# Narrow expert matmuls in separate 32-column groups, and one 128-row product in place of two

## What was changed

The stationary operand of the four output expert matmuls of an f tile was a 128-column slice of `oa_now`, of which 32 columns were of use to the image; it becomes the 32 columns themselves, and each of the four (image k, part hs) writes 32 rows of `low_ps` of its own. They are issued for tiles f and f + 1 together, ahead of `down(f)` for even f. The 24 input matmuls alternate between the two images, whose outputs lie in different 32-row groups. The high and low sums of `low_ps` that were added up in PSUM now stand in separate rows, so `low_o` holds for each image 128 rows: high of both sums (two groups), the low part of the first, and a copy of the high part of the first. `ob_dram` holds eight copies, six high and two low, so that one matmul of 128 rows makes the last product of an image, where two were added before. ScalarE gets two more small copies in a pair, and each of its two old ones has 64 rows in place of 32.

```diff
@@
 RING = 8
 LAG = 6
 PARTS = ((0, 0), (0, 1), (1, 0))
+OB_COPIES = 8
+OB_HIGH = 6
 
 
 RY = (T - 1) / D
...
@@
         ia_dram = nc.dram_tensor("ia_dram", (E, 128, KT * 4 * R), f16).ap()
         ib_dram = nc.dram_tensor("ib_dram", (E, 2, 2, R, F), f16).ap()
         oa_dram = nc.dram_tensor("oa_dram", (E, 128, FT * 2 * R), f16).ap()
-        ob_dram = nc.dram_tensor("ob_dram", (E, 4, R, 2 * D), f16).ap()
+        ob_dram = nc.dram_tensor("ob_dram", (E, OB_COPIES, R, D), f16).ap()
         frac_dram = nc.dram_tensor("frac_dram", (B, 2 * Q), fp32).ap()
         offs_dram = nc.dram_tensor("offs_dram", (B, Q), i32).ap()
         mask_dram = nc.dram_tensor("mask_dram", (3, T, T), fp32).ap()
...
@@
         ewiaT = ia_now.rearrange("p (k t s c) -> p k t s c", k=2, t=KT, s=2)
         ewibT = ib_now
         ewoaT = oa_now[:, 0:2 * N_OA].rearrange("p (k t c) -> p k t c", k=2, t=FT)
-        ewobT = ob_now.rearrange("p (s d) -> p s d", s=2)
+        ewobT = ob_now.rearrange("p (k d) -> p k d", k=2)
         unread = experts[:, cuts_now[-1]:cuts_now[-1] + 8 * D].bitcast(fp32).rearrange("p (k n d) -> p k n d", k=2, n=2)
         aw1 = sb("aw1", [128, KT, A])
         ab1c = sb("ab1c", [A, 1])
...
@@
             def publish_outputs():
 
                 sp.dma_start(oa_dram.rearrange("e p n -> p e n"), oa_all.rearrange("p (e n) -> p e n", e=E)).then_inc(experts_out, 16)
-                for c in range(4):
-                    for e in range(E):
-                        sp.dma_start(ob_dram[e, c], ob_all[e * R:(e + 1) * R, :]).then_inc(experts_out, 16)
-                sp.wait_ge(experts_out, 16 * (1 + 4 * E))
+                for c in range(OB_COPIES):
+                    part = slice(0, D) if c < OB_HIGH else slice(D, 2 * D)
+                    rows = bass.AP(ob_dram.tensor, c * R * D, [[OB_COPIES * R * D, E], [D, R], [1, D]])
+                    sp.dma_start(rows, ob_all[:, part]).then_inc(experts_out, 16)
+                sp.wait_ge(experts_out, 16 * (1 + OB_COPIES))
 
             def pick_expert(n):
                 return bass.ds(sp.value_load(expert_row[0:1, bass.ds(n, 1)], min_val=0, max_val=E - 1), 1)
...
@@
                     v.scalar_tensor_tensor(x2[:, 1 - q, k, :], down_ps[k][:, :], PS_DOWN, xs[:, 1 - q, k, :],
                                            ALU.mult, ALU.add).then_inc(x2_ready, 1)
 
-                def low_part(out, ps, high_ready, ready):
+                def low_i_part():
 
                     for k in range(2):
                         cols = slice(k * T, (k + 1) * T)
-                        high, low = (out[k * 64 + n * 32:k * 64 + (n + 1) * 32, cols] for n in range(2))
-                        dve.wait_ge(high_ready, i * 2 + (k + 1))
-                        v.scalar_tensor_tensor(low, ps[k * 64:k * 64 + 32, cols], ALPHA / W_UP, high,
-                                               ALU.mult, ALU.subtract).then_inc(ready, 1)
+                        high, low = (low_i[k * 64 + n * 32:k * 64 + (n + 1) * 32, cols] for n in range(2))
+                        dve.wait_ge(low_i_hi, i * 2 + (k + 1))
+                        v.scalar_tensor_tensor(low, mid_ps[k * 64:k * 64 + 32, cols], ALPHA / W_UP, high,
+                                               ALU.mult, ALU.subtract).then_inc(low_i_ready, 1)
+
+                def low_o_part():
+
+                    for k in range(2):
+                        cols = slice(k * T, (k + 1) * T)
+                        dve.wait_ge(low_o_hi, i * 2 + (k + 1))
+                        v.scalar_tensor_tensor(low_o[64:96, cols], low_ps[k * 64:k * 64 + 32, cols], ALPHA / W_UP,
+                                               low_o[0:32, cols], ALU.mult, ALU.subtract).then_inc(low_o_ready, 1)
 
                 def hidden_low(g):
 
...
@@
                 if ahead:
                     products(0, 0, 0, 16, w + 1)
                 if ffn:
-                    low_part(low_o, low_ps, low_o_hi, low_o_ready)
+                    low_o_part()
 
             for i in range(-1, NP + 2):
                 body(i, i % 2)
...
@@
                                  ACT.Copy).then_inc(lang_ready, 1)
                     act.wait_ge(act_chain, 1)
 
-                def project(out, ps, filled, ready):
-
-                    act.wait_ge(filled, i + 1)
+                def project_in():
+
+                    act.wait_ge(low_i_ps, i + 1)
                     for k in range(2):
                         rows, cols = slice(k * 64, k * 64 + 32), slice(k * T, (k + 1) * T)
-                        s.activation(out[rows, cols], ps[rows, cols], ACT.Copy, scale=ALPHA / W_UP).then_inc(ready, 1)
+                        s.activation(low_i[rows, cols], mid_ps[rows, cols], ACT.Copy, scale=ALPHA / W_UP).then_inc(low_i_hi, 1)
+
+                def project_out():
+
+                    act.wait_ge(low_o_ps, i + 1)
+                    for k in range(2):
+                        cols = slice(k * T, (k + 1) * T)
+                        s.activation(low_o[0:64, cols], low_ps[k * 64:(k + 1) * 64, cols], ACT.Copy,
+                                     scale=ALPHA / W_UP).then_inc(low_o_hi, 1)
+                    for k in range(2):
+                        cols = slice(k * T, (k + 1) * T)
+                        act.wait_ge(low_o_hi, i * 2 + (k + 1))
+                        s.activation(low_o[96:128, cols], low_o[0:32, cols], ACT.Copy).then_inc(low_o_copied, 1)
 
                 if ffn:
-                    project(low_i, mid_ps, low_i_ps, low_i_hi)
+                    project_in()
 
                 hats = {}
                 if warp and not (isinstance(i, int) and i == -1):
...
@@
                 if tail:
                     moments(1)
                 if ffn:
-                    project(low_o, low_ps, low_o_ps, low_o_hi)
+                    project_out()
 
             for i in range(-1, NP + 2):
                 body(i, i % 2)
...
@@
 
                     for k in range(2):
                         pe.wait_ge(low_o_ready, c * 2 + (k + 1))
+                        pe.wait_ge(low_o_copied, c * 2 + (k + 1))
                         if k == 0:
                             pe.wait_ge(expert_ob_in, c * 32 + 32)
-                        for ws in range(2):
-                            last = t.matmul(down_ps[k][:, :], low_o[:, images(k)], ewobT[:, ws, :],
-                                            start=False, stop=(ws == 1))
-                        last.then_inc(ffn_done, 1)
+                        t.matmul(down_ps[k][:, :], low_o[:, images(k)], ewobT[:, k, :],
+                                 start=False, stop=True).then_inc(ffn_done, 1)
 
                 def down(f):
 
...
@@
                     if f == 0:
                         ge(pe, x2_ready, i * 2)
                         pe.wait_ge(expert_oa_in, i * 32 + 32)
-                    first, end = (f == 0), (f == FT - 1)
-
-
-                    for k in range(2):
-                        at = (k * FT + f) * 2 * R - k * 64
-                        for hs in range(2):
-                            low = t.matmul(low_ps[:, images(k)], oa_now[:, at:at + 128], hidden_parts[:, hs, f % RING, k * T:(k + 1) * T],
-                                           start=(first and k + hs == 0), stop=(end and k + hs == 2))
-                    if end:
-                        low.then_inc(low_o_ps, 1)
+                    first = (f == 0)
+                    if f % 2 == 0:
+                        for g in (f, f + 1):
+                            for k, hs in itertools.product(range(2), range(2)):
+                                at = (k * FT + g) * 2 * R
+                                rows = slice(k * 64 + hs * 32, k * 64 + hs * 32 + 32)
+                                low = t.matmul(low_ps[rows, images(k)], oa_now[:, at:at + 2 * R],
+                                               hidden_parts[:, hs, g % RING, k * T:(k + 1) * T],
+                                               start=(g == 0), stop=(g == FT - 1))
+                        if g == FT - 1:
+                            low.then_inc(low_o_ps, 1)
                     for k in range(2):
                         for n, (hs, ws) in enumerate(PARTS):
                             last = t.matmul(down_ps[k][:, :], hidden_parts[:, hs, f % RING, k * T:(k + 1) * T], woT[:, ws, f, :],
...
@@
                     pe.wait_ge(x1T_ready, i * 2 + 2)
                     pe.wait_ge(expert_i_in, i * 64 + 64)
                     ge(pe, h_ready, c * 2)
-                    for k in range(2):
-                        for m in range(KT):
-                            for n, (ws, xs_) in enumerate(PARTS):
+                    for m in range(KT):
+                        for n, (ws, xs_) in enumerate(PARTS):
+                            for k in range(2):
                                 last = t.matmul(mid_ps[k * 64:k * 64 + 2 * R, images(k)], ewiaT[:, k, m, ws, :], x1T[:, xs_, m, k * T:(k + 1) * T],
                                                 start=(m + n == 0), stop=(m == KT - 1 and n == 2))
```

(6 more changed lines are left out.)

## What the kernel has to compute

```python
x = x + _L0_cond_ref(x, fside_Bx2_0, condB_angle)            # warp
# _L1_cond_ref(x, ids, wi, wo, common_wi_a, ..., experts_wo_b), with B, S, D, F = 64, 128, 512, 2048
def _expert_lora(x, expert_ids, Wa, Wb):
    low = jnp.einsum('bsd,brd->bsr', x, Wa[expert_ids])
    return ALPHA * jnp.einsum('bsr,bor->bso', low, Wb[expert_ids])
hidden_i = jnp.einsum('bsd,fd->bsf', x, wi)
hidden_i += ALPHA * (x @ common_wi_a.T) @ common_wi_b.T
hidden_i += _expert_lora(x, expert_ids, experts_wi_a, experts_wi_b)
hidden_i = jax.nn.relu(hidden_i)
hidden_o = jnp.einsum('bsf,df->bsd', hidden_i, wo)
hidden_o += ALPHA * (hidden_i @ common_wo_a.T) @ common_wo_b.T
hidden_o += _expert_lora(hidden_i, expert_ids, experts_wo_a, experts_wo_b)
x = x + hidden_o
x = x + _L2_cond_ref(...)                                    # pooled attention
x = x + _L3_cond_ref(...)                                    # adapter, layer norm
```

## Where the time went without the edit

| | |
|---|---|
| time before, median of three runs | 2117.67 us (2115.66 to 2120.25) |
| span of the profiled execution | 2140.8 us |
| granted TensorE clock, mean over the span | 0.984 |
| TensorE matmul busy | 1998.4 us (93%), 15230 matmuls |
| VectorE busy | 1912.5 us (89%) |
| ScalarE busy | 981.5 us (46%) |
| GpSimd busy | 1018.6 us (48%) |
| shares of the chain that ended last | TensorE 84%, VectorE 10% |

### Profiler output for the unedited kernel

How to read it: one execution, slowest core, us unless ns; L and a number is a source line. 1 busy time by engine, 2 the same in 40 slices (tenths; PEclk the granted TensorE clock), 3 DMA queues, 4 the chain that set the end, 5 groups by cost and what they waited for, 6 DMA issues and landing times.

```text
span 2140.8 us, 52085 instructions
## 1 busy us (share of the span) xinstructions
PE 1998.4 (93%) x15230; PEld 1427.3 (67%) x15230; DVE 1912.5 (89%) x6474; ACT 981.5 (46%) x2612; POOL 1018.6 (48%) x1066
## 2 busy tenths in 40 slices
PE   4559999999999999999999999999999999999996
PEld 2346667776676777667667777766776776667773
DVE  8888999899899989899999999999999999999942
ACT  2433444454444444444444445444444454445432
POOL 5324554454365536436545555565545554555201
PEclk9779999999999999999999999999999999999998
DMA  9965555665566656555655665565556555654322
GB/s 217 242 174 126 125 138 144 144 158 140 127 141 143 144 135 161 145 131 130 151 136 135 163 151 141 135 141 141 143 137 165 143 139 120 152 140 120 96 78 69
DMA packets 336149, 302.98 MB, mean 142 GB/s; under 512 B 187010, under 2 KB 255692, under 8 KB 335482
## 3 DMA queue, kind: packets, MB, share of 16 engines
q1 hardware_dynamic: 290074, 184.03, 35.2%
q0 software_dynamic: 42624, 109.35, 21.8%
q10 hardware_dynamic: 3168, 6.29, 1.0%
HBM read 273.71 MB, written 65.70 MB: 159 GB/s over the span
## 4 chain that ended last, share of the span: by engine, by line
PE 84%; DVE 10%; issue 4%; DVEq 1%; another core or an unknown queue 0%; DMA 0%; ACT 0%; SPq 0%; POOL 0%; ACTq 0%; POOLq 0%
PE bank L1374 29%; PE bank L1412 28%; PE bank L1406 5%; PE bank L1230 4%; DVE work L883 3%; PE bank L1306 3%; PE bank L1381 2%; PE bank L1349 2%; PE bank L1359 2%; PE bank L1332 2%; PE bank L1423 2%; PE bank L1390 1%; DVE work L897 1%; DVE work L901 1%; PE bank L1314 1%
## 5 line engine op out<-in xcount | busy, mean ns | idle before, releaser
L607 POOL DMA_INDIRECT work<-strips,gather_now x512 | 736.2, 1438 | 159.0 <-issue 136.4
L1374 PE MATMUL bank<-x1T,wiT 128*128 128x256 f16 x6144 | 753.6, 273 | 13.9 <-issue 13.0
L1412 PE MATMUL bank<-woT,hidden_parts 128*128 128x512 f16 x3072 | 747.4, 379 | 0.0
L1374 PEld LDWEIGHTS bank<-x1T,wiT 128*128 128x128 f16 x6144 | 597.4, 98 | 149.9 <-issue 56.3
L883 DVE TENSOR_TENSOR work<-work 128x72 f32<-128x72 f32 x4096 | 681.6, 283 | 11.7 <-issue 3.5
L1199 ACT ACTIVATE hidden<-bank 128x256 f32<-128x256 f32 x512 | 196.5, 384 | 669.9 <-PE bank L1381 365.1
L1412 PEld LDWEIGHTS bank<-woT,hidden_parts 128*128 128x128 f16 x3072 | 279.4, 98 | 242.2 <-issue 1.1
L603 POOL TENSOR_TENSOR gather_now<-group_now,no_offset 128x8 int32<-128x8 int32 x64 | 40.8, 637 | 705.2 <-DVE work L883 693.5
L1406 PE MATMUL bank<-hidden_parts,experts 128*128 128x128 f16 x2048 | 198.1, 219 | 0.0
L1201 ACT ACTIVATE hidden_parts<-bank 128x256 f16<-128x256 f32 x512 | 195.4, 382 | 0.0
L947 DVE TENSOR_TENSOR hidden_parts<-hidden,hidden_parts 128x512 f16<-128x512 f32 x256 | 177.3, 692 | 17.9 <-ACT hidden_parts L1201 12.6
(11 more groups left out here) (201 smaller groups left out, 2431.9 us busy)
## 6 DMA issues: line engine op xcount, KB each, us to landing
strips<-in_x_dram SPq DMA_DIRECT2D x64, 532.0 KB
lw<-in_L_cond_W_dram SPq DMA_DIRECT2D x128, 256.0 KB, 3.0
xs<-in_x_dram SPq DMA_DIRECT2D x64, 256.0 KB, 4.0
experts<-ib_dram SPq DMA_DIRECT2D x64, 256.0 KB
gamma_b<-in_L_cond_gamma_dram SPq DMA_DIRECT2D x64, 256.0 KB, 4.5
x<-in_L_cond_beta_dram POOLq DMA_DIRECT2D x64, 256.0 KB, 5.7
out_dram<-y SPq DMA_DIRECT2D x64, 256.0 KB, 2.1
work<-strips,gather_now POOLq DMA_INDIRECT x512
```

The lines of the kernel that those rows point to most:

```text
L607: g.indirect_dma_start(out=win[:, k, gi, :], out_offset=None, in_=first_half if isinstance(a, int) and a == 0 else flat, in_offset=bass.In ...
L1374: t.matmul(b[:, 0:2 * T], wiT[:, ws, m, tile(f)], x1T[:, xs_, m, :], start=(m == 0 and ws + xs_ == 0), stop=False)
L1412: last = t.matmul(down_ps[k][:, :], hidden_parts[:, hs, f % RING, k * T:(k + 1) * T], woT[:, ws, f, :], start=(first and n == 0), stop=False)
```

## A guess before measuring

TensorE was taken to bound the loop narrowly: 2.7 us saved less 0.8 for entering gave 1.9 us a pair, 61 us over 32 pairs; with about a quarter kept back by waits, 46 us, so 2070 us, range 2032 to 2108.

## Measured

The edit hardly moved the run time (-0.46%).

The changed kernel took 2107.39 us (2105.74 to 2109.34) against 2117.54 us for the kernel before: a ratio of 0.9954, 95% interval 0.9942 to 0.9966, so about 10 us faster, where 46 were forecast. In what follows times are compared as ratios to the kernel before in the same set of runs.

The account below looks back on a forecast made before the run.

Parts of the forecast that it names:

- what TensorE itself would save: TensorE's path per pair: 2.7 us of matmul time less 0.8 us for entering, net 1.9 us, 61 us over 32 pairs.
- 2.7 us of matmul time: Narrow matmuls of a pair: output ones give 1.8 us, input ones 0.5 us, the halved last product 0.43 us.
- 0.8 us for entering the narrow shape: Change from 512-column to narrow matmuls on TensorE: about 0.1 us each, eight new entries in a pair.
- two at a time, as supposed: Matmuls to different 32-column groups: overlap supposed about twofold, giving 1.8 us a pair for the output ones.
- the kernel before shows neither way whether such matmuls overlap: Its narrow matmuls go to one group for 12 in a row, at 52 ns each, so overlap was left open.
- TensorE bounds the loop, narrowly: Steady stretch: TensorE busy 1658 of 1700 us, VectorE 1579, so VectorE has only 7% to spare.
- waits between the engines would keep back a quarter of its saving: Waits handed between engines, with VectorE then busy about 96%: 46 us counted of TensorE's 61 us.
- VectorE's 4.3 us of idle time in a pair: VectorE's order in a pair of about 61 us: some 4.3 us counted as slack.
- The forecast's way to a slower kernel: Groups do not overlap, entering costs 0.8 us against 0.43 saved: +0.37 us a pair, about 2130 us; slower 0.09.
- the extra ScalarE copies cost nothing: Extra ScalarE copies at the end of a pair, where low_o is not needed for some 5 us.

## Looking back

### Why the prediction was right about the way and wrong about the size

**The main cause.** A pair of images is one loop through TensorE and VectorE, and most of the TensorE time that the change saves lies where TensorE waits for VectorE, or goes no further than the next wait. TensorE's work became 1.9 us a pair shorter, and the pair about 0.4 us. With the new order of the 24 input expert matmuls alone the ratio to the kernel before was 0.993 (0.992 to 0.995): the whole gain of the change (0.995). With the grouped output matmuls alone, which save TensorE the most, 1.0 us a pair, it was 0.998 (0.997 to 0.999); with one of the two last low-rank products of each image simply left out, 0.43 us a pair, 1.000.

**What the loop looks like.** From the moment that x1T, the transposed pair of warped images, is complete, VectorE needs 6.1 us until low_i, the expert's low-rank input, is done; TensorE then needs 13 us to the attention scores of the second image; from those VectorE needs 39 us to the second warped image of the next pair; and TensorE, ScalarE and VectorE together need 2.5 us for the next x1T. In the 39 us TensorE gets ahead and then stands still: 0.92 us in a pair before the change, 1.65 us after it.

**Where the 1.9 us went, part by part.** The input order (0.46 us) and the output groups at the end of a pair (0.34 us when they were changed alone) bring the first low-rank product forward, but only by 0.45 us, until VectorE's low_i is what it waits for: TensorE started it 0.45 us behind low_i before, and 0.06 us behind it after. The last product (0.43 us) lies in the shadow of ScalarE's copies of the first hidden tile, and gives 0.05 us. Most of the output groups lie in the 39 us and give nothing; the one ahead of the second scores now holds eight matmuls and costs 0.10 us more. So -0.45 - 0.05 + 0.10 = -0.40 us, 13 us in 32 pairs, where 10 us were measured.

**Right: what TensorE itself would save.** The forecast took 2.7 us of matmul time less 0.8 us for entering the narrow shape, 1.9 us a pair, and 1.9 us it is. For the output matmuls, 1.0 us of it, that is luck: two errors cancel. The four output matmuls of a tile do not run two at a time, as supposed, but all four, in about 56 ns, which saves 16 x (223 - 56) ns = 2.7 us a pair where 1.8 us were counted. Against that, the 8 groups pay 93 ns each for entering (0.74 us), which was counted, and 172 - 56 = 116 ns each for coming out (0.93 us), which was put at nothing. On this the Trainium skill, "TensorEngine Tiling (Array Packing)", Key Properties, says that changing the tiling mode drains the engine; the trace agrees, in that both ways cost time, 93 ns going in and 116 ns coming out. "TensorE: Matmul & The Clock Gate" of the Trainium skill, Part 3, has 2.38 times for three column groups of 512 columns; here eight matmuls of 128 columns, in and out included, are 446 / 321 = 1.4 times as fast.

**Wrong, without harm: that the kernel before shows neither way whether such matmuls overlap.** Its 24 input matmuls, 12 for one image and then 12 for the other, did show it:

```profile
1001.05 1.31 PE L1423 MATMUL bank<-x1T,experts 128*32 128x128 f16 x24
```

Within one image they start 56 ns apart, and one takes 0.22 us from start to end. So 24 one after another would take 23 x 56 + 219 = 1507 ns, and they took 1.31 us: the first four of the second image started 6 to 17 ns behind the last four of the first.

**Wrong: that TensorE bounds the loop, narrowly, and that waits between the engines would keep back a quarter of its saving.** That is the step that failed: of 1.9 us about four fifths were kept back, as the loop runs through VectorE for 39 of its 61 us before the change and for 45 after it. The forecast rested on busy shares (97.5% and 93% in the steady stretch) and on the chain of waits, which ran through TensorE for 84% of the span. But the profile did not name who ended TensorE's 0.92 us wait for the second warped image and called it "issue", and the chain stayed on TensorE there; VectorE's addition had ended 0.14 us before. In a kernel whose time is 1.0004 of it, that with one last product left out, that wait stands under VectorE's name, 41.4 us in all, and the chain runs through VectorE for 48% and through TensorE for 36%. VectorE's 4.3 us of idle time in a pair were no slack either. Some of them belong to that one profiled execution, in which several pairs took 62 to 64 us in place of 61: in the kernel with one last product left out VectorE is idle 100 of 1700 us, 3.6 us a pair. And 1.4 to 1.5 us are its wait for the second image's scores, which TensorE's order sets: with VectorE's masking of these scores moved behind eight products of the warp in the changed kernel, the ratio to the kernel before fell to 0.987 from 0.995, with the same work on both engines.

**Against the rivals.** That TensorE sets the pace, with its saving eaten by the narrow shape, is out: issuing the output matmuls one tile at a time cost TensorE about 1.7 us a pair, 53 us in all, and the kernel became 3 us slower than with the change. That TensorE has time to spare everywhere is out too: 0.86 us a pair more at the start, with the last product issued three times, cost 16 us. The forecast's way to a slower kernel, no overlap between matmuls to different column groups, did not come about. That the extra ScalarE copies cost nothing was right as far as the traces show: they end 4.0 us before the product that reads them (some 5 us were forecast), and from the complete x1T on VectorE's low_i is done after 6.1 us with and without them.

**What stays open.** The sum by stretches gives 13 us and the times 10 us; what makes the difference is not shown. The kernel with the input order alone is 0.07 us a pair shorter than the change by the loop, within the intervals of the two ratios.

### What to carry to other kernels

Two engines that are each busy over 90% of the time, and that hand work to each other once in an iteration, can form one loop in which neither is full. Then a saving counts only on the stretches that the loop runs through on that engine, and only until the next release closes them: follow one iteration from release to release, write down the stretches, and weigh each part of a change by the stretch that it lies in. A wait that the profile calls "issue" has a cause; see what ended just before it ended.

### What the runs showed of the hardware

Matmuls of 32 columns into four different 32-row groups of one PSUM bank, each with its own load of weights and its own moving data, started within 10 ns of each other and passed in about 56 ns, the time of a single one of 128 columns. Each change between the narrow shape and the full one cost about 0.1 us, so that a group of four cost more than four full-width matmuls (172 + 93 against 223 ns), and one of eight 28% less (321 against 446 ns).

Taking an addition of 0.96 us out of VectorE's order freed nearly nothing, since a register load of 0.85 us on VectorE's own queue had run behind it.
